# Twelve stages on one core: norms and router of the second top-1 stage made in the last chunk of the first attention, those of a top-2 stage in the neighbour attention, and the first loads on semaphores of their own

### Which function is being tuned?

```python
x = x + 0.5 * L0_ffn(layernorm(x))     # 8 experts, top 1, softmax over all logits
x = x + L0_attn(layernorm(x))          # gated kernel attention: causal conv, state carried over tokens
x = x + 0.5 * L0_ffn(layernorm(x))
x = x + 0.5 * L1_ffn(layernorm(x))     # 8 experts, top 2, hidden 512
x = x + L1_attn(layernorm(x))          # softmax attention, 16 heads
x = x + 0.5 * L1_ffn(layernorm(x))
x = x + 0.5 * L2_ffn(layernorm(x))     # gate, up and down, each routed to 2 of 8
x = x + L2_attn(layernorm(x))          # neighbour attention: weighted means over 8 preceding differences
x = x + 0.5 * L2_ffn(layernorm(x))
x = x + 0.5 * L3_ffn(layernorm(x))     # 2 shared and 16 routed experts, top 2
x = x + L3_attn(layernorm(x))          # linear scan over tokens
x = x + 0.5 * L3_ffn(layernorm(x))

def layernorm(x): return (x - mean(x)) / sqrt(var(x) + 1e-5)
def L0_ffn(x):
    logits = x @ router_w.T + router_b
    e = argmax(logits);  p = softmax(logits)[e]
    return p * (x @ expert_w[e] + expert_b[e])
```

### Which lines change?

The opening block now issues the constants and the first quarter of x on one semaphore, and the first weights, the rest of x and the selector table each on one of its own, and waits for none; the first stage waits for each where it uses it, and it makes the bfloat16 copies itself, on VectorE between its first norm and its router and on GpSimd. The start values of the counters are set by four engines in place of one, and two memsets are gone. The first attention makes, in its last chunk and epilogue, the first norm, the first router and the second norm of the top-1 stage behind it; in TensorE's program there the scores of the third step come after the hosted norm. The neighbour attention makes the first norm and router of the top-2 stage behind it; for that its outputs go through banks 4 and 5 alone in place of pairs, and its sums, turns and additions are put in another order.

```diff
+        elif stage == "L0":
+            self.route = Route(k, st, "route", 8, 1, 1, "all", k.rows, bias=w["router_b"], later=later, bank=bank)
...
+class Opening:
...
+        else:
+            pe.wait_ge(self.x_here, 16)
+
+    def pe_logits(self, pe):
+        pe.wait_ge(self.weights_here, 16)
+
+    def cast(self, eng, name):
+        rows, a, b = self.where[name]
+        eng.tensor_copy(self.casts[name][:, :], self.select[0:rows, a:b])
+
+    def dve(self, dve):
+        k, left = self.k, self.expert_b
+        dve.wait_ge(self.weights_here, 16)
+        for part in range(3):
+            dve.tensor_copy(k.expert_b_parts[:, part, :], left)
+            dve.drain()
+            if part < 2:
+                dve.tensor_tensor(self.bias_rest[:, :], left, k.expert_b_parts[:, part, :], ALU.subtract)
+                dve.drain()
+                left = self.bias_rest[:, :]
+        dve.tensor_copy(k.ident_bf[:, :], k.ident)
+        dve.wait_ge(self.select_here, 16)
+        self.cast(dve, "selector8")
+        dve.drain()
+
+    def pool(self, pool):
+        pool.wait_ge(self.select_here, 16)
+        self.cast(pool, "selector16")
+        self.cast(pool, "chunk_selector")
+
...
+def two_ahead(eng, main, steps, route_step, norm_step, begun=False, norm_after=None, route_after=None, between=None):
 
     if not begun:
         for step in range(steps):
             norm_step(0, step)
+        if between:
+            between()
         for step in range(steps):
             route_step(0, step)
             norm_step(1, step)
...
-            two_ahead(pe, expert, E, route_step, norm_step,
+            def first(n, step):
+                if opening and step == 0:
+                    opening.pe_centre(pe, n)
+                norm_step(n, step)
+
+            if opening:
+                for step in range(E):
+                    first(0, step)
+                opening.pe_logits(pe)
+                for step in range(E):
+                    route_step(0, step)
+                    first(1, step)
+            two_ahead(pe, expert, E, route_step, norm_step, begun=begun or opening is not None,
                       norm_after=norm_after if ahead else None, route_after=route_after if ahead else None)
...
@@ -1364,6 +1425,7 @@
          parts_ready, scale_ready, weight_ready, exped, values_ready, summed, sum_ready, mixed_ready, guided_made, guided_out,
          out_ready, done) = (k.counter(x) for x in names)
         block = s.enter_context(nc.Block())
+        ahead = follows(k, st, later=0, norm_later=0, banks=(7,), centre_bank=6, bank=7)
 
         def two_banks(b, at=0):
...
 
             def turn(b):
                 pe.wait_ge(mixed_ready.sem, mixed_ready.at(b))
-                pe.wait_ge(guided_out.sem, guided_out.at(b - 2))
+                pe.wait_ge(guided_out.sem, guided_out.at(b - 1))
                 for t in range(TPB):
-                    mm = pe.matmul(k.bank[5 + b % 2 * 2][0:G, t * P:(t + 1) * P], mixed[:, tile(b, t), P:V], k.ident[:, :],
+                    mm = pe.matmul(k.bank[5][0:G, t * P:(t + 1) * P], mixed[:, tile(b, t), P:V], k.ident[:, :],
                                    start=True, stop=True)
                 mm.then_inc(guided_made.sem, 1)
 
             def add_up(b):
                 pe.wait_ge(guided_out.sem, guided_out.at(b))
-                pe.wait_ge(done.sem, done.at(b - 2))
...
             window_sums(0)
-            for b in range(NB):
-                if b + 1 < NB:
-                    window_sums(b + 1)
-                turn(b)
-                if b > 0:
-                    add_up(b - 1)
-            add_up(NB - 1)
+            window_sums(1)
+            turn(0)
+            window_sums(2)
+            add_up(0)
+            turn(1)
+            pe.wait_ge(done.sem, done.at(0))
+            ahead.pe(pe, "centre")
+            window_sums(3)
+            add_up(1)
+            turn(2)
+            ahead.pe(pe, "variance")
+            add_up(2)
+            ahead.pe(pe, "spread")
+            turn(3)
+            ahead.pe(pe, "logits")
+            add_up(3)
+            ahead.pe(pe, "by_token")
+            ahead.pe(pe, "turn")
 
...
             mix(0)
-            for b in range(NB):
-                if b + 1 < NB:
-                    mix(b + 1)
-                guide_out(b)
+            mix(1)
+            guide_out(0)
+            mix(2)
+            guide_out(1)
+            ahead.act(act, "square")
+            mix(3)
+            guide_out(2)
+            ahead.act(act, "deviation")
+            guide_out(3)
+            for step in ("logits", "exp", "rows"):
+                ahead.act(act, step)
 
         @block.vector
...
-            for b in range(NB):
-                add_to_x(b)
+            invert_sums(2)
+            add_to_x(0)
+            invert_sums(3)
+            add_to_x(1)
+            ahead.dve(dve, "invert")
+            add_to_x(2)
+            ahead.dve(dve, "norm")
+            add_to_x(3)
+            ahead.dve(dve, "choose")
+            ahead.dve(dve, "weigh")
 
     once = ("win_guide_size", "win_guide_unit", "win_guide_turned", "win_guide_ready", "win_dot_scale", "win_weight")
...
-    with nc.Block() as block:
+    with ExitStack() as s:
+        local = lambda name, shape, dt=F32: s.enter_context(nc.sbuf_tensor(k.fresh(name), shape, dt))
+        ahead = follows(k, local, later=0, norm_later=0, banks=(7, 1), centre_bank=6, bank=6)
+        ahead.second.bank0 = k.bank[0]
+        block = s.enter_context(nc.Block())
+
...
 
             def chunk(c, b, nxt, prev):
                 product(c, b, 0)
+                if not nxt:
+                    ahead.pe(pe, "centre")
                 pe.wait_ge(oT_ready.sem, oT_ready.at(c * 2 - 3))
                 if nxt:
                     turn_keys(c + 1, 1 - b)
...
                 if nxt:
                     for p in range(PAIRS):
                         new_state(c, b, p)
+                else:
+                    ahead.pe(pe, "variance")
                 product(c, b, 1)
+                if not nxt:
+                    ahead.pe(pe, "spread")
+                    pe.wait_ge(ahead.norm.normed.sem, ahead.norm.normed.at(0))
                 if prev:
                     turn_o(c - 1, nxt)
                 for p in range(PAIRS):
                     score(c, b, 2, p)
                 if prev:
                     project(c - 1)
+                if not nxt:
+                    ahead.pe(pe, "logits")
                 output_from_state(c, b)
+                if not nxt:
+                    ahead.pe(pe, "by_token")
                 for p in range(PAIRS):
                     if nxt:
                         score(c + 1, 1 - b, 0, p)
...
 
             def epilogue():
                 pe.wait_ge(oT_ready.sem, oT_ready.at(NCH * 2 - 3))
+                ahead.second.pe_centre(pe, 1)
+                ahead.second.pe_variance(pe, 1)
+                pe.wait_ge(ahead.route.shifted.sem, ahead.route.shifted.at(0))
                 turn_o(NCH - 1, False)
+                ahead.second.pe_spread(pe, 1)
                 project(NCH - 1)
+                ahead.pe(pe, "turn")
 
             each_chunk(pe, prologue, chunk, epilogue)
...
                 if nxt:
                     copy_gates(c + 1, 1 - b)
+                else:
+                    ahead.act(act, "square")
                 if prev:
                     deviation(c - 1)
+                    if not nxt:
+                        ahead.act(act, "deviation")
                     oT_copies(c - 1)
+                if not nxt:
+                    ahead.act(act, "logits")
                 o_copies(c)
 
             def epilogue():
+                ahead.second.act_square(act, 1)
                 deviation(NCH - 1)
+                ahead.second.act_deviation(act, 1)
+                ahead.act(act, "exp")
                 oT_copies(NCH - 1)
+                ahead.act(act, "rows")
 
...
                     factor_of_o(c - 1)
                 if nxt:
                     keys_values(c + 1, 1 - b)
+                else:
+                    ahead.dve(dve, "invert")
                 mask_scores(c, b, 1)
                 if nxt:
                     add_state(c, b)
                 next_x(c, b, 1)
                 if nxt:
                     scan_decays(c + 1, 1 - b, (0, 1))
+                else:
+                    ahead.dve(dve, "norm")
                 mask_scores(c, b, 2)
                 if prev:
                     add_to_x(c - 1)
                 if nxt:
                     scan_decays(c + 1, 1 - b, (2, 3))
                     mask_scores(c + 1, 1 - b, 0)
+                else:
+                    ahead.dve(dve, "choose")
 
...
             def epilogue():
                 variance(NCH - 1)
                 factor_of_o(NCH - 1)
+                ahead.second.dve_invert(dve, 1)
+                ahead.dve(dve, "weigh")
+                ahead.second.dve_norm(dve, 1)
                 add_to_x(NCH - 1)
 
...
-        k.loads = 4
```

(42 more changed lines are left out.)

### What does the profiler show before the change?

The page is one execution under the profiler, slowest core; times in us unless marked ns, Lnnn a source line. Parts: engine busy times, 40 slices in busy tenths (PEclk is TensorE's granted clock), DMA queues, the critical chain, the costliest instruction groups (busy, mean ns, idle before and its releaser), DMA issues. The chain is left out here.

```text
span 3168.3 us, 37505 instructions
## 1 busy us (share of the span) xinstructions
PE 2903.2 (92%) x12432; PEld 1261.5 (40%) x12432; DVE 1743.4 (55%) x2912; ACT 1334.6 (42%) x2334; POOL 379.6 (12%) x410
## 2 busy tenths in 40 slices
PE   5886999986999889999999989999999889999988
PEld 2344666662444322222222234444444544444333
DVE  3567888864322488888888413232332432333455
ACT  2362111112455558888888855531111321212343
POOL 0224565540000320000000000000000000000000
PEclk8998999998999889999999999999999889999999
DMA  1134222201000121020200020000000000000000
GB/s 78 40 103 136 79 87 89 89 17 63 0 0 0 35 59 26 13 37 13 33 15 3 3 86 0 0 13 1 0 1 0 1 1 0 1 0 1 0 1 14
DMA packets 52641, 90.45 MB, mean 29 GB/s; under 512 B 9668, under 2 KB 40260, under 8 KB 49348
## 3 DMA queue, kind: packets, MB, share of 16 engines
q1 hardware_dynamic: 52508, 88.77, 9.8%
HBM read 70.20 MB, written 18.22 MB: 28 GB/s over the span
## 5 line engine op out<-in xcount | busy, mean ns | idle before, releaser
L2075 DVE TENSOR_REDUCE big<-psum 128x2 f32<-128x1024 f32 x512 | 604.0, 1221 | 76.3 <-PE psum L1904 72.4
L2037 ACT ACTIVATE probs<-psum 128x512 f32<-128x512 f32 x1024 | 553.2, 600 | 136.3 <-PE psum L1925 131.8
L1925 PE MATMUL psum<-big,k_ops 128*128 128x512 bf16 x1024 | 317.0, 386 | 8.5 <-ACT probs L2037 6.9
L621 PE MATMUL psum<-xn,big 128*128 (+1 forms) x512 | 234.8, 603 | 4.7 <-ACT probs L686 2.0
L825 PE MATMUL psum<-big 128*128 128x512 f32 x512 | 236.3, 601 | 1.2 <-DVE big L993 1.2
L993 DVE TENSOR_TENSOR big<-xn,psum 128x512 f32<-128x512 f32 x128 | 87.4, 687 | 268.1 <-PE psum L815 268.0
L858 PE MATMUL psum<-probs,big 128*128 128x512 f32 x512 | 230.4, 592 | 2.0 <-DVE x L1011 2.0
L841 PE MATMUL psum<-big 128*128 128x512 f32 x512 | 230.7, 595 | 0.0
L730 DVE SCALAR_TENSOR_TENSOR weighted<-psum,big,weight 128x512 f32<-128x512 f32 x64 | 48.1, 751 | 331.1 <-PE psum L633 331.1
L633 PE MATMUL psum<-probs,big 128*128 128x512 f32 x512 | 230.2, 592 | 0.0
L1925 PEld LDWEIGHTS psum<-big,k_ops 128*128 128x128 bf16 x1024 | 81.2, 97 | 333.6 <-ACT probs L2037 260.7
(11 more groups left out here) (457 smaller groups left out, 3752.1 us busy)
## 6 DMA issues: line engine op xcount, KB each, us to landing
big<-step_rows SPq DMA_DIRECT2D x16, 1024.0 KB, 4.7
qkv_chunks<-big SPq DMA_DIRECT2D x48, 256.0 KB, 2.3
big<-qkv_chunks SPq DMA_DIRECT2D x16, 768.0 KB, 4.6
big<-since_rows SPq DMA_DIRECT2D x32, 256.0 KB, 5.3
big<-in_L SPq DMA_DIRECT2D x1, 6168.0 KB, 17.3
big<-in_L SPq DMA_DIRECT2D x1, 4185.0 KB, 12.9
big<-q_parts SPq DMA_DIRECT2D x27, 128.0 KB
k_ops<-k_parts SPq DMA_DIRECT2D x9, 384.0 KB
```

Of the source, the lines that this page charges most:

```text
L621: pe.matmul(k.bank[3 + m % 3][:, :], w["we1"][:, e, c, :], xn[:, bass.ts(n, TB)], start=True, stop=True).then_inc(pre.sem, 1)
L1925: pe.matmul(k.bank[2 + m % 3][:, :], k_ops[:, g % 2, h, kt * P:(kt + 1) * P], q_ops[:, g % 2, i % QB, h, :], start=True, stop=True).then_i ...
L2037: act.activation(probs[:, kt % 2, h, :], k.bank[2 + m % 3][:, :], ACT.Exp, scale=SCALE).then_inc(expd.sem, 1)
L2075: dve.tensor_reduce(into, k.row_pair[hp].rearrange("p (h t) -> p h t", h=2), AX.X, ALU.max).then_inc(row_max.sem, 1)
```

### How fast was the old version?

| what | value |
|---|---|
| time, median of three | 3178.13 us |
| the profiled execution: its own time, its span | 3170.12 us, 3168.3 us |
| TensorE, VectorE, ScalarE, GpSimd busy | 92%, 55%, 42%, 12% |
| mean granted TensorE clock, share of full speed | 0.958 |
| last chunks of the first attention, 640 to 712 us: TensorE busy, clock | 61.59 us, 0.91 |
| its handover, 712 to 736 us | 12.50 us, 0.70 |
| end of the neighbour attention, 2520 to 2552 us | 25.78 us, 0.84 |
| its handover, 2552 to 2575 us | 10.00 us, 0.56 |
| opening after the loads, 17 to 42 us | 12.85 us, 0.80 |

### What was predicted before the run?

TensorE, 92% busy, was taken to wait at three places while a norm and a router are made step by step across three engines. 3178.1 - 11 - 10 - 6 = 3151 us, range 3144 to 3160.

### What happened to the run time?

Faster: a run takes 1.1% less time than it did.

The changed kernel takes 3142.52 us, the median of four runs (3136.83 to 3148.59), against 3178.11 us before (3177.68 to 3178.44) on the same chip: a ratio of 0.9888, 95% interval 0.987 to 0.9907, so 35.6 us or 1.1% faster.

A forecast was written before the change was run, and what follows sets the result against it.

The forecast's parts named there:

- Opening: At the kernel's start: first centring matmul near 6 us in place of 17.10, copies in VectorE's idle time; worth 11 us.
- First attention: Into the second top-1 stage: almost all of the 20.7 us gap leaves, less costs in the last chunk; net 10 us.
- ScalarE's square and VectorE's reciprocal ahead of the score masks: First attention's last chunk: square ahead of its deviation and reciprocal ahead of the score masks cost about 3.5 us.
- spreading and the wait for the norm: First attention's last chunk: spreading and the wait for the hosted norm cost about 2.5 us.
- Logits and transposes: First attention's last chunk: the hosted router's logits and transposes cost about 2.5 us.
- The last projection: End of the first attention's last chunk: the second norm beside this projection costs under 1 us.
- Neighbour attention: Into the next top-2 stage, a 20.4 us gap: norm, centring and logits move into gaps; net 6 us.
- Choosing and weighing: Behind the neighbour attention: about 6.5 us of small VectorE steps still follow the last update of x.
- The slower side: Hosted waits stretch both tails until both gaps are used up and holes halve TensorE's clock there: 3195 us; slower 0.02.

### Why was the prediction right in direction and too slow in size?

The main cause of the 35 us is that three prefixes of stages, in which TensorE waited for a norm and a router, are now made while it has other work or start sooner. The largest is that of the second top-1 stage: 20.7 us between the last update of x and the first expert weights became 1.3 us, at a cost of 5 us in the last chunk. Put in alone, this part took the kernel from 3178.35 to 3162.78 us; the opening alone made 3171.3, the neighbour attention alone 3170.95.

The forecast was 3151 us, 27 less than before, with a range down to 3144; measured were 3142.52, below the range, and, timed again, 3144.55.

- **Opening, forecast 11 us.** The first matmul was expected near 6 us and came at 7.10 in place of 17.10; at the first expert weights 9.6 us are left (40.36 against 30.80). The copies did fit ahead of the router, and no step of TensorE or VectorE there waits for the weights or the selector. So the mechanism was right. With the opening alone the median gained 7.0 us, with an interval from 3 to 10. In its trace it was still 10.6 us ahead near 1780 us and only 7.6 one update of x later, where its clock was 0.93 against 1.00 in the unchanged kernel: a gain made at the start is not sure to reach the end.
- **First attention, forecast 10 us net: this is the step that failed.** Alone it is worth 15.6 us (11 to 20). The removal was sized well: 20.7 us, of which 1.3 stay where 1 was expected. The cost was not: 9 us were charged to the last chunk, and its length, from its first product to the end of its last projection, grew by only 5.0, from 35.1 to 40.1 us. ScalarE's square and VectorE's reciprocal ahead of the score masks, spreading and the wait for the norm were charged with 6 and cost 4.5. Logits and transposes cost 1.5 in place of 2.5. The last projection starts 0.7 us later through the second norm, where up to 1 was expected, but takes 1.99 us in place of 3.58: it runs at 2.4 GHz, where before it ran at 1.2. It took 1.95 to 1.99 us in all three traces with this host, and 3.58 to 3.78 in all five without it. Hosted matmuls stand ahead of it in what had been idle time; which of them bring the clock back was not tried. The forecast priced hosted work as a cost alone and had no term for the clock.
- **Its experts.** Their first 24 us run at a granted clock of 0.93, where the same experts had 0.81. In the kernel with this part alone the 14.4 us saved at the first weights are 15.4 at the end of that stage. That was not in the sum either.
- **Neighbour attention, forecast 6 us net.** Alone 7.4 us (3 to 9). In its trace the tail ends 4.4 us later, as the forecast 4 to 5, and the gap behind shrinks from 19.7 to 8.0. Choosing and weighing still follow the last update and take 6.4 us, as forecast; the other 1.6 us are the transpose back, the rows and the start of the next stage. The terms that the forecast named, 20.4 less 6.5 less 4 to 5, give 9 to 10 and not 6; what it took off beyond them it did not name.
- **The slower side.** Neither tail was stretched to the length of its gap, and no hole halved the clock there: 690 to 716 us ran at 0.87.

The three parts alone add up to 30 us, which is 3148, inside the range. That the whole gives 5 us more is within what their intervals allow, so it is not shown that the parts help each other. The traces do show that a part's worth changes with where the clock falls. The table gives the times of the same updates of x, in us, and in brackets how far the changed kernel is ahead:

| update of x | unchanged, 3179.04 us | changed, 3143.67 us | changed, 3142.12 us |
|---|---|---|---|
| last of the first stage | 112.90 | 101.65 (11.3) | 103.41 (9.5) |
| first attention, ahead of its last chunk | 678.83 | 667.50 (11.3) | 663.16 (15.7) |
| last of the top-1 stage behind it | 826.31 | 798.34 (28.0) | 793.72 (32.6) |
| last ahead of the neighbour attention | 2503.16 | 2477.85 (25.3) | 2473.09 (30.1) |
| first behind the neighbour attention | 2722.64 | 2687.62 (35.0) | 2685.80 (36.8) |

In the first changed execution the opening is worth 11.3 us, the first attention 16.6 and the neighbour attention 9.7, and 2.7 are lost between the two; in the second it is 9.5, 16.9 and 6.8 with 2.5 lost. The neighbour attention's 9.7 goes with a clock of 0.87 over the 80 us that hold it and its handover (2478 to 2558 us); the second execution (2473 to 2553) and the kernel with that part alone (2495 to 2575) have 0.81 there. The second execution gains elsewhere: in the first chunks of the first attention it keeps 2.4 GHz, where the other two fall to 1.2. Two traces of the unchanged kernel, 3170.12 and 3179.04 us, part there by 6.8 us, and so, by 6.9, do two traces of kernels with the changed opening that are alike up to that point. Kernels with and without each part of the change show either. Whether the change makes the fall rarer was not shown; it would take many traces. Such a fall also makes the value of a part depend on the runs it is compared with: with the first attention put back, the other two parts in place, the kernel took 3169.18 us, 24.6 more than the whole, and about 7 of these lie in that stretch, ahead of anything that the first attention hosts.

The Trainium skill, TensorE: Matmul & The Clock Gate, Part 1, says that one kernel can begin with a different number of slow matmuls from run to run. The traces agree: the second centring of the opening took 1.68 us in one execution of the unchanged kernel and 2.08 in another. They show the same in the middle of a kernel and at a larger price, 6.8 us.

### What carries over to other kernels?

A stage's prefix, a chain of short steps over three engines, cost its whole 20.7 us here where nothing else ran, and 5.0 us where it was put between the steps of a chain that itself waits. Price the hosted steps by the queue that they block, and look in a trace whether they fall into a gap behind which TensorE ran at half rate: here the host's own last projection and the first experts of the next stage got cheaper. Before terms of 10 us are compared with a total, take two or three traces of the same kernel: here the first traced execution was 8 us faster than the typical timed one, and one part was worth 9.7 us in one execution of the changed kernel and 6.8 in another.

### What was not expected of the hardware?

Two executions of the unchanged kernel do the same up to a point and then run at different clocks. Their windows of 18 us ahead of it, with the same 136 matmuls, first of the one of 3170.12 us, then of the one of 3179.04:

```profile
270.00:288.00 18.00, 17.34 (x136) 10.15 (x132) 15.19 (x25) 0.00 (x0) 13.28 (x11) 0.97 0.47 155
```

```profile
272.00:290.00 18.00, 17.22 (x136) 10.20 (x132) 14.97 (x25) 0.00 (x0) 13.05 (x10) 0.97 0.46 151
```

Both then have the same two short waits on TensorE. The timeline behind them, in the same order:

```profile
286.91 1.11 PE L2561 MATMUL psum<-big 64*128 64x64 f32 x16 [0.66 <-POOL big L2698]
289.38 1.13 PE L2533 MATMUL psum<-big 64*128 64x512 f32 x4 [1.36 <-DVE big L2758]
290.44 2.00 PE L2570 MATMUL psum<-big 128*128 128x64 f32 x16
```

```profile
288.77 1.11 PE L2561 MATMUL psum<-big 64*128 64x64 f32 x16 [0.66 <-POOL big L2698]
291.24 2.08 PE L2533 MATMUL psum<-big 64*128 64x512 f32 x4 [1.36 <-DMA big<-qkv_chunks]
293.25 3.67 PE L2570 MATMUL psum<-big 128*128 128x64 f32 x16
```

Four matmuls take 1.13 us in one and 2.08 in the other: 2.4 GHz was kept in one execution and 1.2 GHz granted in the other, behind the same work and waits of the same length. The second wait is put down to VectorE in the one and to a DMA in the other, but that does not decide it: with the neighbour attention alone as a host the profile names the DMA too, and 2.4 GHz was kept:

```profile
289.81 1.13 PE L2619 MATMUL psum<-big 64*128 64x512 f32 x4 [1.36 <-DMA big<-qkv_chunks]
```

What decides it stays open.
